# Recurrences over four steps in one unit of 512 columns: a two-layer graph kernel on one core

## The chip, the cores and the metric

The kernel runs on one NeuronCore of a Trainium2 chip. The metric is device time in microseconds (us) from the start of the launch to its end. Three runs of the kernel before took 775.75 to 776.27 us, median 775.83 us. Five engines work side by side, each on its own in-order list of instructions: PE multiplies matrices, ACT applies functions, DVE and POOL do elementwise arithmetic, SP starts the DMA transfers. They wait for each other on semaphores.

## What is computed

The input is 128 graphs of 128 nodes with 128 features. Layer 0 is a graph convolution (normalized adjacency, linear to 256, batch norm, ReLU, linear to 128, batch norm) with residual and layer norm. Layer 1 is two graph convolutions followed by recurrences, again with residual and layer norm. The recurrences matter here:

```
h = relu(adj @ (x @ Wg0 + bg0));  h = relu(adj @ (h @ Wg1 + bg1))
for p in 1, 2, 3, 4:
    nw = 128 // p                            # windows of p nodes each
    wins = h[:, :nw*p].reshape(B*nw, p, 128)
    h0 = c0 = 0
    for t in range(p):
        i, f, g, o = split(wins[:, t] @ Wih[p].T + h_t @ Whh[p].T + bias)
        c = sigmoid(f)*c + sigmoid(i)*tanh(g)
        h_t = sigmoid(o)*tanh(c)
    h[:, last node of each window] = h_t     # read by the next p
```

Each p reads what the p before it wrote, so one graph's recurrences are a chain of 1 + 2 + 3 + 4 steps.

## The kernel before

The first 146 us compute layer 0 up to its second batch norm; they are the same in both kernels. Then the 128 graphs are worked off in 8 groups of 16 graphs.

**Threads.** A group's work is split into two threads which run one group apart. Thread x does the two convolutions of group g+1 and its recurrences for p = 1 and 2; thread y does the recurrences for p = 3 and 4 of group g, and its final norm. A third strand, w, does the first layer norm of the group after that. One pass over all three is a turn: one turn FIRST, six turns LOOP (g = 1 to 6), one turn LAST, in which thread x also does p = 3 and 4 of the last group (marked `+`) after thread y has done those of the group before.

**Units.** A recurrence step is cut into units, named by p, step s and half c: `421` is p = 4, step 2, second half of the graphs. A unit of p = 4 has 8 graphs x 32 windows = 256 columns, one of p = 3 has 336, those of p = 1 and 2 have 512. For each unit:

- PE `input`: 3 matmuls (split precision) for each gate from the node values; `hidden`: 3 for each gate from the unit's last state. Steps s = 1 have three gates (i, g, o) and no `hidden`, the others four (f, i, g, o). So 9 or 12 matmuls each. Every matmul goes through the helper of L521.
- ACT `gates` (L792) from PSUM, `tanh` of the cell (L805), some `hi` (L832).
- DVE `c1` (L1015), `fc` = f*c (L1020), `ig` = i*g (L1025), `cell` (L1031), `h` (L1038), `hi` and `lo` (L1043, L1047), the 16-bit state in two parts. POOL does some `c1`, `fc`, `lo` (L1129, L1134, L1140) and the power -1/2 of the layer norms (L1124).

`hidden` of step s+1 waits for `hi`, and at its third matmul for `lo`, of step s of its half. `input` of the first step of the next p waits for `lo` of the last step. A thread has four PSUM banks, one for each gate, shared by its units in turn: `input` of a unit waits, gate by gate, until ACT has read that gate of the unit before.

**Order.** The order of every engine in the three turns is a table of names (`PE_FIRST`, `ACT_LOOP`, `DVE_LAST` and so on); the table `AWAY` says which `c1`, `fc`, `lo` run on POOL, which `hi`, `apply1`, `apply2` on ACT. `agg1`, `lin1`, `lin2`, `agg2` are the two convolutions (`Lagg1`, `Llin1`, `Llin2` their low parts on DVE), `yT`, `norm1`, `sum1`, `stats1`, `moments1`, `apply1` the first layer norm, `norm2` to `apply2` the final one. The last digit is the chunk of 4 graphs, or the half; stage `d` of `moments` is the power on POOL.

Of the kernel before, what the change touches and what calls it, by code (L numbers as in the profile page):

```python
# [92 lines left out]
def gate_no(u, q):  # L93
# [14 lines left out]
    agg1.0 agg1.1 agg1.2 agg1.3 input.310 input.311 input.320 lin1.0 lin1.1 hidden.320 norm1.0 input.321 norm1.1
    hidden.321 lin2.0 lin2.1 input.330 hidden.330 lin1.2 agg2.0 input.331 hidden.331 lin1.3 norm1.2 input.410
    lin2.2 agg2.1 input.411 norm1.3 input.420 lin2.3 agg2.2 hidden.420 agg2.3 input.421 hidden.421 input.110  # L110
    input.430 hidden.430 input.111 input.431 hidden.431 input.112 input.113 input.440 hidden.440 input.210
# [2 lines left out]
    agg1.0 agg1.1 input.310 agg1.2 agg1.3 input.311 input.320 lin1.0 lin1.1 lin1.2 lin2.0 hidden.320 lin2.1 lin1.3
    agg2.0 lin2.2 agg2.1 lin2.3 input.321 agg2.2 agg2.3 hidden.321 input.110 input.111 input.112 input.330
    hidden.330 input.113 input.210 input.331 hidden.331 input.211 input.220 input.410 hidden.220 input.411
    input.221 hidden.221 input.420 hidden.420 input.310+ input.421 hidden.421 input.311+ input.320+ hidden.320+
    input.430 hidden.430 input.321+ hidden.321+ input.431 hidden.431 input.330+ hidden.330+ input.331+ hidden.331+
    input.440 hidden.440 input.410+ input.441 input.411+ hidden.441 input.420+ hidden.420+ norm2.0 input.421+
    hidden.421+ norm2.1 input.430+ hidden.430+ norm2.2 input.431+ norm2.3 hidden.431+ input.440+ hidden.440+  # L120
    input.441+ hidden.441+ norm2.0+ norm2.1+ norm2.2+ norm2.3+"""
ACT_FIRST = """
# [1070 lines left out]
```

## Time and profile before

| | |
|---|---|
| runs | 775.75, 775.83, 776.27 us |
| profiled execution | 776.41 us, its span 774.50 us |
| PE, DVE, ACT, POOL busy | 742.4, 685.7, 645.8, 140.8 us |
| matmuls and weight loads | 5287 each |
| turn FIRST (146.2 to 203.0) | 56.8 us |
| turns LOOP (203.0 to 650.4) | 73.3 to 75.6 us each |
| turn LAST (650.4 to the end) | 124.1 us |

How to read it: busy time is a sum over instructions. PE's matmuls overlap at their ends, so a matmul's own duration is longer than the distance to the next. What a stretch of PE costs is therefore read from start to start in the timeline. A square bracket behind a row of the timeline is the idle time before it and what ended it. For PE the idle time is what another engine costs; for the other engines it costs nothing by itself.

### The profile page before, as it was taken

To read this page: it belongs to the slowest core of one execution; us is meant where nothing else is said; L and a number is where in the kernel's file an instruction comes from. 1 tells how busy PE (TensorE), PEld (TensorE's weight loads), DVE (VectorE), ACT (ScalarE), POOL (GpSimd) and SP (SyncE) were. 2 spreads that over 40 slices of the span, in tenths; PEclk is the share of its full clock that TensorE was granted. 3 is DMA by queue.
4 is the path that set the end of the run, shared out by engine and by line. 5 is a ranking of instruction groups with operands and counts; after the bars stand their busy time and mean duration, and the time that the engine had idled before them with its cause. 6 is when DMAs were issued, how large, how long until landed. Compare 5 with 4: busy or idle time off the path is not lost.

```text
span 774.5 us, 15447 instructions
## 1 busy us (share of the span) xinstructions
PE 742.4 (96%) x5287; PEld 499.0 (64%) x5287; DVE 685.7 (89%) x1748; ACT 645.8 (83%) x1342; POOL 140.8 (18%) x119
## 2 busy tenths in 40 slices
PE   8999899988999999999999999999999999999993
PEld 7777444454577667766775676668666866656782
DVE  3999987788799999999999999999999999888698
ACT  3777699278889988988898989888988898798785
POOL 0000000021202330233023202410141133100123
PEclk9999999999999999999999999999999999999996
DMA  7343000110100030003000300030002000000002
GB/s 255 110 122 95 0 1 0 54 55 1 55 2 2 1 110 1 1 2 110 2 2 1 110 2 1 1 110 1 1 15 97 1 1 28 28 1 1 2 2 108
DMA packets 16050, 28.87 MB, mean 37 GB/s; under 512 B 2288, under 2 KB 3440, under 8 KB 15728
## 3 DMA queue, kind: packets, MB, share of 16 engines
q1 hardware_dynamic: 15984, 28.02, 11.1%
q8 instruction: 38, 0.62, 0.3%
q14 instruction: 28, 0.23, 0.1%
HBM read 19.62 MB, written 8.39 MB: 36 GB/s over the span
## 4 chain that ended last, share of the span: by engine, by line
PE 53%; DVE 21%; ACT 20%; issue 4%; POOL 1%; DVEq 0%; ACTq 0%; POOLq 0%
PE ps L521 52%; ACT gbuf_x L792 5%; ACT gbuf_y L792 5%; DVE z L1006 3%; ACT z L792 3%; DVE lst_y L977 3%; ACT gbuf_x L805 2%; DVE z L1091 2%; PE ps L682 2%; ACT z L818 1%; DVE cell_x L1031 1%; DVE gbuf_x L1025 1%; DVE gbuf_x L1020 1%; DVE gbuf_x L1038 1%; ACT z L805 1%
## 5 line engine op out<-in xcount | busy, mean ns | idle before, releaser
L521 PE MATMUL ps<-z,W 128*128 128x256 f16 (+2 forms) x1872 | 311.8, 319 | 6.6 <-DVE z L1047 6.1
L521 PEld LDWEIGHTS ps<-z,W 128*128 128x128 f16 x1872 | 178.7, 98 | 111.9 <-DVE z L1047 9.1
L792 ACT ACTIVATE gbuf_x<-ps,gbias 128x512 f32<-128x512 f32 (+2 forms) x194 | 119.7, 670 | 5.4 <-PE ps L521 5.3
L792 ACT ACTIVATE gbuf_y<-ps,gbias 128x256 f32<-128x256 f32 (+1 forms) x252 | 114.5, 502 | 8.8 <-PE ps L521 8.7
L521 PE MATMUL ps<-hst_y,W 128*128 128x256 f16 (+1 forms) x840 | 114.5, 286 | 0.0
L792 ACT ACTIVATE z<-ps,gbias 128x336 f32<-128x336 f32 (+2 forms) x178 | 92.1, 579 | 12.2 <-PE ps L521 11.8
L521 PEld LDWEIGHTS ps<-hst_y,W 128*128 128x128 f16 x840 | 81.7, 98 | 21.1 <-DVE hst_y L1047 0.5
L521 PE MATMUL ps<-hst_x,W 128*128 128x512 f16 (+2 forms) x312 | 60.6, 343 | 0.2 <-DVE hst_x L1047 0.2
L1124 POOL TENSOR_TENSOR lmv_x<-lmv_x,minus_half 128x8 f32<-128x8 f32 x16 | 28.5, 1783 | 167.8 <-DVE lmv_x L997 167.8
L521 PE MATMUL ps<-z,hst_x 128*128 (+1 forms) x128 | 55.2, 593 | 1.7 <-ACT z L777 1.7
L521 PE MATMUL ps<-gbuf_y,hst_x 128*128 128x512 f16 x219 | 52.5, 379 | 2.5 <-DVE gbuf_y L873 2.5
L873 DVE SCALAR_TENSOR_TENSOR z<-ps,z 128x512 f16<-128x512 f32 x64 | 43.2, 685 | 12.6 <-ACT z L835 7.1
L777 ACT ACTIVATE z<-z,bn x64 | 45.2, 800 | 4.8 <-DVE bn L927 4.8
L521 PEld LDWEIGHTS ps<-hst_x,W 128*128 128x128 f16 x312 | 30.3, 98 | 26.0 <-DVE hst_x L1047 0.5
L805 ACT ACTIVATE gbuf_x<-cell_x 128x512 f32<-128x512 f32 (+2 forms) x57 | 34.9, 613 | 14.1 <-DVE cell_x L1031 13.2
L747 ACT ACTIVATE z<-ps 128x1024 f32 (+1 forms) x32 | 32.8, 1024 | 16.2 <-PE ps L521 16.2
L1038 DVE SCALAR_TENSOR_TENSOR gbuf_x<-gbuf_x 128x512 f32<-128x512 f32 (+2 forms) x57 | 37.6, 660 | 9.6 <-ACT gbuf_x L805 7.6
L521 PEld LDWEIGHTS ps<-z,hst_x 128*128 128x128 f32 x128 | 24.2, 190 | 32.3 <-issue 30.9
L893 DVE BATCH_NORM_STATS2 hst_y<-z (+1 forms) x64 | 40.9, 681 | 0.0
L805 ACT ACTIVATE gbuf_y<-cell_y 128x256 f32<-128x256 f32 (+1 forms) x70 | 32.2, 460 | 9.4 <-DVE cell_y L1015 6.2
L809 ACT ACTIVATE yT<-z,bn 128x512 f32<-128x512 f32 x32 | 25.6, 829 | 13.5 <-DVE bn L927 13.3
L1124 POOL TENSOR_TENSOR lmv_y<-lmv_y,minus_half 128x8 f32<-128x8 f32 x16 | 28.7, 1791 | 43.6 <-DVE lmv_y L997 43.6
(156 smaller groups left out, 1379.6 us busy)
## 6 DMA issues: line engine op xcount, KB each, us to landing
...
```

Of the source, the lines that this page charges most:

```text
L521: return pe.matmul(o, w, m, start=start, stop=stop, skip_group_check=True)
L747: a(z[:, :, bass.ds(k * CH, CH)], ps[:, 2 + 2 * (i % 2):4 + 2 * (i % 2), :], ACT.Copy, scale=1.0 / WS).then_inc(z_cp, 1)
L777: a(at, at, ACT.Relu, bias=bn1[:, 3, h:h + 1], scale=bn1[:, 2, h:h + 1]).then_inc(r_act, 1)
L792: a(gate_buf(u, q), gate_bank(g, u, q), ACT.Tanh if q == "g" else ACT.Sigmoid, bias=gbias[:, at:at + 1], scale=scale).then_inc(g_a[t], 1)
L805: a(gate_buf(j, "i"), cell[t][:, j.c % 2, 0:j.n], ACT.Tanh).then_inc(tc_a[t], 1)
L809: a(yT[:, j % 2, :], z[:, 0, g * GC + j * CH:g * GC + (j + 1) * CH], ACT.Identity, bias=bn2[:, 3, 0:1], scale=bn2[:, 2, 0:1]).then_inc(yT_ ...
L873: return v.scalar_tensor_tensor(out=o, in0=full, scalar=scale, in1=high, op0=ALU.mult, op1=ALU.subtract)
L893: last = v.bn_stats(stats1[:, h, bass.ds(k, 1), :].rearrange("p a s -> p (a s)"), z[:, h, bass.ds(k * CH, CH)])
L977: last = v.bn_stats(lst[t][:, j * CB + b, :], y[:, b * P:(b + 1) * P])
L1006: last = v.tensor_scalar(o[:, at], y[:, at], lmv[t][:, g % 2, 5, k:k + 1], lmv[t][:, g % 2, 6, k:k + 1], ALU.mult, ALU.add)
L1038: v.scalar_tensor_tensor(out=gate_buf(u, "g"), in0=gate_buf(u, "o"), scalar=HS, in1=gate_buf(u, "i"), op0=ALU.mult, op1=ALU.mult).then_inc ...
L1124: gp.tensor_tensor(lmv[t][:, g % 2, 5, some], lmv[t][:, g % 2, 4, some], minus_half[:], ALU.pow).then_inc(rs_p[t], 1)
```

## The change

For thread y, each step of p = 4 becomes one unit of all 16 graphs, 512 columns, named `410`, `420`, `430`, `440`; the units `411` to `441` are gone from it. Thread x in the last turn keeps its eight units of 256 (`410+` to `441+`). `input.410` now waits for both halves of p = 3, `norm2` for `lo.440`. All order tables are new, and `AWAY` moves some operations between engines.

```diff
-Y_PLAN = [(p, s, c, HALF * c, HALF) for p in (3, 4) for s in range(1, p + 1) for c in range(2)]
+XY_PLAN = [(p, s, c, HALF * c, HALF) for p in (3, 4) for s in range(1, p + 1) for c in range(2)]
+Y_PLAN = XY_PLAN[:2 * 3] + [(4, s, 0, 0, GB) for s in range(1, 5)]
...
-X_LAST = lstm_units("x", X_PLAN + Y_PLAN)[0]
+X_LAST = lstm_units("x", X_PLAN + XY_PLAN)[0]
...
 PE_LOOP = """
...
-    input.441 hidden.441 input.211 norm2.0 norm2.1 input.220 hidden.220 norm2.2 input.221 hidden.221 norm2.3"""
...
+    input.113 input.440 input.210 hidden.440 input.211 input.220 hidden.220 norm2.0 norm2.1 input.221 norm2.2
+    hidden.221 norm2.3"""
...
-    "c1": {"p": {"110", "311", "311+"}},
-    "fc": {"p": {"320", "320+", "321+", "440+", "441"}},
...
-    "lo": {"p": {"210", "220", "420", "420+", "421+", "430", "441", "441+"}},
+    "c1": {"p": {"110", "310"}},
+    "fc": {"p": {"221", "320", "320+", "321", "321+", "330", "330+", "331", "440+"}},
...
+    "lo": {"p": {"220", "311+", "321+", "330", "410+", "421+", "441+"}},
...
-    "apply1": {"a": {1, 3}},
+    "apply1": {"a": {1}},
...
         def windows(hp, u, t):
 
+            if u.nb == GB:
+                return by_time(hp)[:, :, t:t + u.p * (u.nw - 1) + 1:u.p, :]
             return by_time(hp)[:, u.c, t:t + u.p * (u.nw - 1) + 1:u.p, :]
...
         def folded(ap, u):
+            if u.nb == GB:
+                return ap.rearrange("p (r w b) -> p r w b", w=u.nw, b=BI)
             return ap.rearrange("p (w b) -> p w b", b=u.nb)
...
                 elif u.p == 4 and u.s == 1:
-                    pe.wait_ge(*done("lo", lo_s, g, unit(3, 3, u.c, t)))
+                    if u.nb == GB:
+                        pe.wait_ge(*done("lo", lo_s, g, unit(3, 3, 0, t)))
+                        pe.wait_ge(*done("lo", lo_s, g, unit(3, 3, 1, t)))
+                    else:
+                        pe.wait_ge(*done("lo", lo_s, g, unit(3, 3, u.c, t)))
...
-                            pe.wait_ge(g_a[t], gate_count(g, unit(4, 4, 1, t), BANK_GATE[j]))
+                            pe.wait_ge(g_a[t], gate_count(g, unit(4, 4, 0, t), BANK_GATE[j]))
```

PE in a LOOP turn, from `hidden.420` to the end of the recurrences for p = 4. Before (`ps<-z,W` is an input product, 128x512 x9 one of p = 1, `hst_y,W` a hidden product of thread y, `adjh,z` a piece of the second convolution):

```order
L521 MATMUL ps<-hst_y,W 128x256 x12
L521 MATMUL ps<-adjh,z 128x128 x12
L521 MATMUL ps<-z,W 128x256 x12
L521 MATMUL ps<-hst_y,W 128x256 x12
L521 MATMUL ps<-z,W 128x512 x9
L521 MATMUL ps<-z,W 128x256 x12
L521 MATMUL ps<-hst_y,W 128x256 x12
L521 MATMUL ps<-z,W 128x512 x9
L521 MATMUL ps<-z,W 128x256 x12
L521 MATMUL ps<-hst_y,W 128x256 x12
L521 MATMUL ps<-z,W 128x512 x18
L521 MATMUL ps<-z,W 128x256 x12
```

After, from `hidden.420` on:

```order
L518 MATMUL ps<-hst_y,W 128x512 x12
L518 MATMUL ps<-z,W 128x512 x30
L518 MATMUL ps<-hst_y,W 128x512 x12
L518 MATMUL ps<-z,W 128x512 x30
L518 MATMUL ps<-hst_y,W 128x512 x12
L518 MATMUL ps<-z,W 128x512 x21
L518 MATMUL ps<-hst_x,W 128x512 x12
L518 MATMUL ps<-idh,z 128x128 x16
L518 MATMUL ps<-z,W 128x512 x12
```

The pairs of 256-column products have become single products of 512. Between one hidden product of p = 4 and the next there now stand an input product of p = 1 or 2 (9), the input product of the next step (12), and again one of p = 1 or 2 (9).

POOL in a LOOP turn, from `c1` of p = 3 to the `lo` or `fc` of the last units of p = 2. Before (`lmv_x`, `lmv_y` are the powers of the first and the final norm, `z<-gbuf_x,z 128x64x8` is `lo.220`):

```order
L1129 TENSOR_TENSOR cell_y<-gbuf_y 128x336
L1134 TENSOR_TENSOR z<-z,cell_y 128x336
L1124 TENSOR_TENSOR lmv_x<-lmv_x,minus_half 128x8
L1140 TENSOR_TENSOR hst_y<-z,hst_y 128x256
L1129 TENSOR_TENSOR cell_x<-gbuf_x 128x512
L1140 TENSOR_TENSOR hst_y<-gbuf_y,hst_y 128x256
L1134 TENSOR_TENSOR gbuf_y<-gbuf_y,cell_y 128x256
L1124 TENSOR_TENSOR lmv_x<-lmv_x,minus_half 128x8
L1140 TENSOR_TENSOR hst_x<-gbuf_x,hst_x 128x512
L1140 TENSOR_TENSOR z<-gbuf_y,z 128x32x8
L1124 TENSOR_TENSOR lmv_y<-lmv_y,minus_half 128x8
L1140 TENSOR_TENSOR z<-gbuf_x,z 128x64x8
```

After:

```order
L1130 TENSOR_TENSOR cell_y<-gbuf_y 128x336
L1135 TENSOR_TENSOR z<-z,cell_y 128x336
L1135 TENSOR_TENSOR gbuf_y<-gbuf_y,cell_y 128x336 x2
L1135 TENSOR_TENSOR z<-z,cell_y 128x336
L1141 TENSOR_TENSOR z<-gbuf_y,z 128x42x8
L1125 TENSOR_TENSOR lmv_x<-lmv_x,minus_half 128x8
L1130 TENSOR_TENSOR cell_x<-gbuf_x 128x512
L1125 TENSOR_TENSOR lmv_x<-lmv_x,minus_half 128x8
L1141 TENSOR_TENSOR z<-gbuf_x,z 128x64x8
L1125 TENSOR_TENSOR lmv_y<-lmv_y,minus_half 128x8
L1135 TENSOR_TENSOR gbuf_x<-gbuf_x,cell_x 128x512
```

The low parts of p = 4 and of `210` have left POOL; the products f*c of p = 3 have come to it, and `fc.221` (`gbuf_x<-gbuf_x,cell_x 128x512`), which now stands behind `lo.220` and the power of the final norm.

ACT at the end of a LOOP turn, from the gates of `220` to the tanh of `221`. Before (`z<-z,lmv_x` is `apply1`, `z<-z,lmv_y` is `apply2`, `z<-gbuf_x 128x64x8` is `hi.220`):

```order
L792 ACTIVATE gbuf_x<-ps,gbias 128x512 x4
L818 ACTIVATE z<-z,lmv_x 128x128 x4
L805 ACTIVATE gbuf_x<-cell_x 128x512
L792 ACTIVATE gbuf_x<-ps,gbias 128x512 x3
L832 ACTIVATE z<-gbuf_x 128x64x8
L826 ACTIVATE z<-z,lmv_y 128x128 x4
L792 ACTIVATE gbuf_x<-ps,gbias 128x512
L805 ACTIVATE gbuf_x<-cell_x 128x512
```

After:

```order
L793 ACTIVATE gbuf_x<-ps,gbias 128x512 x4
L806 ACTIVATE gbuf_x<-cell_x 128x512
L833 ACTIVATE z<-gbuf_x 128x64x8
L793 ACTIVATE gbuf_x<-ps,gbias 128x512 x4
L827 ACTIVATE z<-z,lmv_y 128x128 x4
L806 ACTIVATE gbuf_x<-cell_x 128x512
```

`hi.220` has moved ahead of the gates of `221`, the last gate (o) of `221` ahead of `apply2`, and `apply1` away.

## Rows read from the trace of the kernel before

**Rows 1.** The page, busy time by engine (share of the span), instructions.

```profile
PE 742.4 (96%) x5287; PEld 499.0 (64%) x5287; DVE 685.7 (89%) x1748; ACT 645.8 (83%) x1342; POOL 140.8 (18%) x119
```

**Rows 2.** PE by turn: stretch, its length, busy (instructions), clock, DMA share, GB/s.

```profile
203.00:276.26 73.26, 73.25 (x576) 1.00 0.02 5
276.26:350.88 74.62, 73.78 (x577) 1.00 0.08 29
350.88:426.51 75.63, 73.78 (x577) 1.00 0.08 29
```

**Rows 3.** Timeline of PE in the sixth LOOP turn: start, length, instructions.

```profile
619.03 1.47 PE L521 MATMUL ps<-hst_y,W 128*128 128x256 f16 x12
620.34 3.42 PE L521 MATMUL ps<-z,W 128*128 128x512 f16 x21
...
641.66 2.75 PE L521 MATMUL ps<-hst_x,W 128*128 128x512 f16 x12
644.25 0.66 PE L521 MATMUL ps<-idh,z 128*128 128x128 f16 x8
```

**Rows 4.** Groups by shape, PE: count, busy us, mean ns, idle before.

```profile
L521 PE MATMUL ps<-hst_y,W 128*128 128x256 f16 x504 | 61.9, 273 | 0.0
L521 PE MATMUL ps<-hst_x,W 128*128 128x512 f16 x192 | 44.1, 379 | 0.0
```

**Rows 5.** Groups by shape, ACT, DVE and POOL.

```profile
L792 ACT ACTIVATE gbuf_x<-ps,gbias 128x512 f32<-128x512 f32 x160 | 104.7, 705 | 2.0 <-PE ps L521 1.9
L792 ACT ACTIVATE gbuf_y<-ps,gbias 128x256 f32<-128x256 f32 x154 | 67.6, 477 | 1.4 <-PE ps L521 1.3
L805 ACT ACTIVATE gbuf_x<-cell_x 128x512 f32<-128x512 f32 x48 | 30.9, 643 | 9.2 <-DVE cell_x L1031 8.9 <-DVE cell_x L1015 0.2 <-POOL cell_x L1129 0.2
L1038 DVE SCALAR_TENSOR_TENSOR gbuf_x<-gbuf_x 128x512 f32<-128x512 f32 x48 | 33.4, 695 | 5.3 <-ACT gbuf_x L805 3.9
L1129 POOL TENSOR_TENSOR cell_x<-gbuf_x 128x512 f32<-128x512 f32 x8 | 10.9, 1360 | 33.4 <-ACT gbuf_x L792 33.4
L1124 POOL TENSOR_TENSOR lmv_y<-lmv_y,minus_half 128x8 f32<-128x8 f32 x16 | 28.7, 1791 | 43.6 <-DVE lmv_y L997 43.6
```

**Rows 6.** Timeline around the start of the fifth LOOP turn (501.19), several engines.

```profile
492.42 2.75 PE L521 MATMUL ps<-hst_x,W 128*128 128x512 f16 x12
500.92 0.63 ACT L832 ACTIVATE z<-gbuf_x 128x512 f16<-128x512 f32 x1
501.04 0.68 DVE L1020 TENSOR_TENSOR gbuf_x<-gbuf_x,cell_x 128x512 f32<-128x512 f32 x1
501.63 1.80 POOL L1140 TENSOR_TENSOR z<-gbuf_x,z 128x512 f16<-128x512 f32 x1 [1.50 <-ACT z L832]
503.82 0.67 DVE L1031 TENSOR_TENSOR cell_x<-gbuf_x 128x512 f32<-128x512 f32 x1
506.47 0.69 DVE L1047 TENSOR_TENSOR z<-gbuf_x,z 128x512 f16<-128x512 f32 x1
507.27 3.15 PE L521 MATMUL ps<-z,W 128*128 128x336 f16 x21 [0.72 <-DVE z L1047]
```

**Rows 7.** Timeline, the same place at the start of the third LOOP turn.

```profile
351.33 1.16 POOL L1140 TENSOR_TENSOR z<-gbuf_x,z 128x512 f16<-128x512 f32 x1 [1.50 <-ACT z L832]
351.35 1.17 DVE L999 TENSOR_TENSOR lmv_y<-lmv_y 128x8 f32<-128x8 f32 x1
```

**Rows 8.** Timeline of PE in turn FIRST: three of its seven waits.

```profile
164.01 1.16 PE L521 MATMUL ps<-adj_t,z 128*128 128x128 f32 x8 [0.57 <-DVE z L1006]
...
180.29 0.84 PE L521 MATMUL ps<-adjh,z 128*128 128x128 f16 x12 [0.75 <-DVE z L873]
...
189.00 6.38 PE L521 MATMUL ps<-z,W 128*128 128x512 f16 x21 [1.93 <-DVE z L1047]
```

**Rows 9.** Timeline of DVE after the last hidden product of turn LAST.

```profile
759.54 1.29 DVE L1091 TENSOR_TENSOR z<-ps,z 128x512 f32<-128x512 f32 x2
...
760.75 0.42 DVE L1038 SCALAR_TENSOR_TENSOR gbuf_x<-gbuf_x 128x256 f32<-128x256 f32 x1
```

More of the change, by code:

```diff
@@ L103 @@
 PE_FIRST = """
-    norm1.0- norm1.1- norm1.2- norm1.3- warm.9 warm.9 agg1.0 agg1.1 lin1.0 lin1.1 norm1.0 agg1.2 lin2.0 agg1.3
-    norm1.1 agg2.0 lin1.2 lin2.1 input.110 agg2.1 norm1.2 lin1.3 lin2.2 norm1.3 input.111 lin2.3 agg2.2 agg2.3
+    norm1.0- norm1.1- norm1.2- norm1.3- warm.9 warm.9 agg1.0 agg1.1 lin1.0 lin1.1 agg1.2 norm1.0 agg1.3 lin2.0
+    norm1.1 lin1.2 lin2.1 lin1.3 norm1.2 agg2.0 agg2.1 norm1.3 lin2.2 input.110 lin2.3 agg2.2 input.111 agg2.3
     input.112 input.113 input.210 input.211 input.220 hidden.220 input.221 hidden.221"""
@@ L107 @@
 PE_LOOP = """
[L108 to L111, printed above, removed]
-    input.441 hidden.441 input.211 norm2.0 norm2.1 input.220 hidden.220 norm2.2 input.221 hidden.221 norm2.3"""
@@ L113 @@
-PE_LAST = """
[L114 to L121, printed above, removed]
@@ new lines @@
+ACT_FIRST = """
+    yT.0- yT.1- yT.2- yT.3- apply1.1- yT.0 agg1.0 agg1.1 yT.1 lin1.0 lin1.1 agg1.2 agg1.3 yT.2 lin2.0 lin1.2 yT.3
+    lin2.1 lin1.3 agg2.0 agg2.1 lin2.2 gates.110.igo lin2.3 tanh.110 agg2.2 gates.111.igo agg2.3 tanh.111
+    gates.112.igo gates.113.ig tanh.112 gates.113.o tanh.113 hi.112 hi.113 gates.210.igo tanh.210 gates.211.igo
+    tanh.211 gates.220.figo apply1.1 tanh.220 gates.221.figo hi.220 tanh.221"""
+ACT_LOOP = """
+    gates.310.igo agg1.0 gates.311.igo agg1.1 tanh.310 agg1.2 agg1.3 lin1.0 yT.0 gates.320.f lin1.1 tanh.311
+    gates.320.igo lin1.2 yT.1 gates.321.fi tanh.320 gates.321.g yT.2 gates.321.o hi.320 tanh.321 gates.330.fig yT.3
+    lin2.0 tanh.330 gates.330.o lin2.1 lin1.3 gates.331.figo hi.330 tanh.331 lin2.2 hi.331 agg2.0 lin2.3 agg2.1
+    gates.410.igo agg2.2 tanh.410 agg2.3 apply1.1 hi.410 gates.110.i gates.420.f gates.110.g gates.420.i
+    gates.110.o gates.420.g gates.111.ig tanh.110 gates.420.o gates.111.o tanh.420 tanh.111 hi.420 gates.112.ig
+    gates.430.fig gates.112.o tanh.112 gates.430.o gates.113.ig tanh.430 hi.112 tanh.113 gates.113.o gates.210.ig
+    hi.113 gates.210.o gates.440.fig tanh.210 gates.211.i gates.440.o gates.211.go tanh.440 tanh.211 hi.440
+    gates.220.figo tanh.220 hi.220 gates.221.figo apply2.0 tanh.221 apply2.1"""
@@ L200 @@
-    moments2.0.d fc.440+ moments2.1.d lo.441+ moments2.0+.d moments2.1+.d"""
+    c1.310 fc.320 fc.321 c1.110 fc.330 fc.331 lo.330 fc.221 lo.220 lo.311+ fc.320+ fc.321+ lo.321+ fc.330+ lo.410+
+    lo.421+ moments2.0.d fc.440+ moments2.1.d lo.441+ moments2.0+.d moments2.1+.d"""
 AWAY = {
-    "c1": {"p": {"110", "311", "311+"}},
-    "fc": {"p": {"320", "320+", "321+", "440+", "441"}},
-    "hi": {"a": {"113", "210", "220", "320", "321", "321+", "330+", "331", "411+", "420+", "421", "421+", "430", "431", "431+", "440", "441", "441+"}},
@@ L711, in turn_c @@
                         t = "x" if late(g) else "y"
-                        pe.wait_ge(*done("lo", lo_s, g, unit(4, 4, j // 2, t)))
+                        pe.wait_ge(*done("lo", lo_s, g, unit(4, 4, j // 2 if late(g) else 0, t)))
                         if late(g):
```

124 lines of the change are left out of this document (56 added, 68 removed), and 3 rows, old and new, of the table AWAY.

## The prediction

> **What bounds the kernel now.** I read the busy times first, then PE turn by turn, then PE's timeline with its idle brackets, and last the places where PE waits. PE is busy 742.4 of 774.5 us [rows 1], so the question is where the other 32 us lie and whether the change can reach them. In the first LOOP turn PE is busy 73.25 of 73.26 us; in the following ones 73.78 of 74.62 [rows 2]. The same instructions run in both, but the first has no waiting group ahead of it. So a turn costs 73.26 us of pure streaming and 74.62 - 73.26 = 1.36 us for the passage from one group to the next; one passage cost 1.0 us more (75.63). Inside a turn PE waits for nobody. DVE and ACT have 10 to 17% to spare [rows 1]: work taken from them shortens nothing there by itself. What the change can reach is the streaming itself, six passages (6 x 1.36 + 1.0 = 9.2 us), turn FIRST and turn LAST.
>
> **Streaming.** Per group, p = 4 has 45 input and 36 hidden products for each half: 162 matmuls of 256 columns become 81 of 512. This holds for seven groups, 567 matmuls fewer; the eighth stays. Twelve of 256 columns take 620.34 - 619.03 = 1.31 us from start to start, 109.2 ns each; twelve of 512 take 644.25 - 641.66 = 2.59 us, 215.8 ns each [rows 3]. A pair saves 2 x 109.2 - 215.8 = 2.6 ns, in all 567 x 2.6 ns = **-1.5 us**. By busy time it would look larger: 61.9 us / 504 = 122.8 and 44.1 / 192 = 229.7 ns [rows 4], 15.9 ns a pair, 9.0 us. But a group's busy time contains the overlapping end of each block, 1.47 us shown for a block that is followed after 1.31 [rows 3]. I take the start-to-start value and keep 9.0 as the other end.
>
> The rows show a fixed cost of about 2.6 ns a matmul. The Trainium skill (TensorEngine Tiling (Array Packing), section Instruction Overhead) speaks of about 60 cycles for each matmul; read as a cost on top of the columns, at the granted 2.4 GHz, that is an estimate of 25 ns, and 567 of them would give back 14 us. The start-to-start distance here speaks against that reading.
>
> **ACT, DVE, POOL.** Two gate activations of 477 ns become one of 705 [rows 5], likewise for the tanh and the DVE operations, so these engines get lighter in every turn. I cost this at nothing: PE's streaming covers it. What covers the new unit's own latency is the point. After a hidden product of 512 columns its state takes gate, i*g, cell, tanh, h and hi: with about 0.7 us for each ACT or DVE operation [rows 5], six of them, 4.1 us if nobody is in the way. In thread x, whose steps of p = 2 have 512 columns already, it took from 492.42 + 2.59 = 495.01 to 500.92 + 0.63 = 501.55, 6.5 us, with a norm's statistics queued between [rows 6]. Under it PE now has 9 + 12 + 9 matmuls, 30 x 215.8 ns = 6.5 us. So the cover holds even at the upper end. At the start of p = 4 it is thinner: between `input.410` and `hidden.420` stand a piece of convolution (0.67 us), 12 and 9 matmuls, 5.2 us, and ACT has an `apply1` of some 1.6 us ahead of `hi.410`; and `input.211` follows `lo.113` closely. I take **0** for new waits inside a turn, with 0.5 us for each of seven groups, 3.5 us, as the upper end; below nothing is excluded, since PE has no wait there to lose.
>
> **The passage between groups**, counted from the end of `hidden.221` (500.69; call it T). Before: ACT's `hi.220` ran at T + 0.2, POOL's `lo.220` T + 0.9 to 2.7, DVE's `fc.221` at T + 0.35, `cell.221` at T + 3.1, the last `lo` ended at T + 6.5, and PE's second input product of p = 3 started at T + 6.6 after an idle 0.72 [rows 6]. The rest of the 1.36 us lies in the `agg1` products ahead of it, the last of which needs the o gate of `221`, queued behind an `apply2` on ACT, and in the first `lin1`. After: the o gate comes ahead of `apply2`, so the wait of `agg1` goes; of the 0.64 us that 1.36 leaves beside the 0.72 I give it half, 0.35 us rounded up. What is late next is `lo.221` as before. DVE loses `apply1` (1.1 us) and `fc.221` (0.68) from that chain, but `fc.221` now waits on POOL behind `lo.220` and a power. `hidden.220` ends 1.0 us earlier ahead of T than it did (one norm product more stands between), and `hi.220` is no longer behind three gates of `221` (3 x 0.7 us at most, [rows 5]): it ends near T - 2.0 in place of T + 0.9. Then `lo.220` (1.2 to 1.8, [rows 6, 7]) ends at T - 0.8 to T - 0.2, the power (1.8) at T + 1.0 to 1.6, `fc.221` (1.36, [rows 5]) at T + 2.4 to 3.0, and `cell.221` starts there, 0.7 to 0.1 us earlier than before. Between no gain and 0.7 I take 0.35, the size of the o gate's wait: 6 x 0.35 = **-2.1 us**. The ends: all of it, -9.2 us; or, if `hi.220` is not earlier at all, `fc.221` ends 1.8 + 1.8 + 1.36 = 5.0 us after 501.6, at 506.6, and `cell.221` comes 2.8 us later than at 503.82: 6 x 2.8, +17 us.
>
> One thing the trace shows of POOL and DVE: at the start of the third LOOP turn a 128x8 operation of DVE, begun 0.02 us after a `lo` of POOL, took 1.17 us, just the POOL operation's 1.16 [rows 7]; in the next passages the same `lo` of POOL took 1.80 us instead [rows 6]. One of the two stands still. The Trainium skill (SBUF — State Buffer, section SBUF: two separate sides) has it as an exclusive lock: whoever begins first holds the shared port for the whole instruction. The rows agree. It speaks against the change, which puts four f*c of p = 3 and `fc.221` on POOL. By the rows one such block costs up to 1.1 us where it hits the passage, and that is the 1.0 us of turn 75.63; I leave it in as it was.
>
> **Turn FIRST.** Seven waits of PE, 0.36 to 1.93 us, 5.3 us in all; three of them are in [rows 8]. The second `agg1` pair waits for an `apply1`, which the new DVE order puts ahead of the low parts (about 0.85 us earlier); the fourth `agg2` waited 0.75 us directly behind its `lin2` and now has an input product of 9 matmuls between; the wait for `lo.113` (1.93) stays, some 0.3 us shorter. That is 1.9, I take **-2.0 us** (ends: -4, if most go, and +1, if moved waits replace them).
>
> **Turn LAST.** Thread x's own p = 4 now runs nearly alone at the end. `input.411+` follows `hidden.331+` after 9 matmuls of 109 ns and three norm products of 0.5 us, 2.4 us, while the state of `331+` needs gate, i*g, cell, tanh, h, hi and lo of about 0.5 us each, 3.5 to 4: a new wait of about +1.3 us. Against it, behind the last hidden product DVE did two sums (1.2 us) before `h.441+` [rows 9]; one of them now stands behind it: -0.6; and less of the final norm of thread y competes there: -0.5. Sum **+0.2 us** (ends -2 and +3).
>
> **Sum.** 776.41 - 1.5 - 2.1 - 2.0 + 0.2 = 771.0 for the profiled execution, which is 0.58 above the median of the runs; against the median 770.4 us.
>
> **Rivals.**
> - *The new turn end is paced by POOL.* The deciding point is when `hi.220` ends: later than about T - 1.2, and `fc.221` on POOL becomes the last before `cell.221`. For it speaks that POOL's durations stretch (1.16 to 1.80); against it, the order of ACT. If it is 1.6 us late at each passage, 6 x 1.6 = 9.6 in place of the 2.1 gained: 776.41 - 1.5 - 2.0 + 0.2 + 9.6, less 0.58, is 782 us. Chance 0.15.
> - *Given back.* PE reaches the passage earlier and waits there longer, since its end is set by DVE's chain (statistics, `apply2`, low part), and new waits of turn LAST eat the gain of FIRST. Then only the streaming's 1.5 us at most remain: 775 us. For it: the first `lin1` of a turn already follows DVE closely. Chance 0.17.
> - *The matmul's fixed cost is what busy time says*, 15.9 ns a pair: another 7.5 us, 763 us. Against it: the start-to-start distances. Chance 0.04. With the 14 us by which the Trainium skill's 60 cycles were read above (TensorEngine Tiling (Array Packing), Instruction Overhead) it would be some 758 us.
> - *The forecast*: 770.4 us, its own range 767.5 to 773.5. Chance 0.64.
>
> **Numbers.** About 0.2%, 1.6 us, is what a measurement of this kernel can tell from no change. Faster: 0.64 + 0.04, and a little of the second rival, 0.70. Same: 0.15. Slower: 0.15. The range that should hold the time 8 times in 10 goes from 766.5 to 777 us: the forecast, the second rival, and new waits inside the turns.
>
> **What would show it.** Streaming: the blocks of 12 hidden products of thread y start 2.59 us apart from what follows, and a LOOP turn without its passage takes 73.0 us. Passage: turns of about 74.1 us; `fc.221` on POOL ends before or with the statistics; the o gate of `221` comes ahead of `apply2`. Inside: no idle bracket ahead of `hidden.420` to `hidden.440` and `input.211`. FIRST ends at about 201. LAST has a wait ahead of `input.411+`. It would be wrong if PE shows idle brackets that name `hi` or `lo` of 512 columns inside the turns, or if LOOP turns are 75 us or longer.

## The result and the profile after

The changed kernel takes 782.38 us (median of 6 runs, 782.01 to 783.61) against 775.77 us in 6 runs of the kernel before: a ratio of 1.0091, 95% interval 1.0080 to 1.0101. It is slower; the forecast was 770.4 us. Its profiled execution took 782.44 us, span 780.7.

The page's busy row, to be read against [rows 1]:

```profile
PE 740.6 (95%) x4720; PEld 443.5 (57%) x4720; DVE 683.9 (88%) x1639; ACT 619.8 (79%) x1162; POOL 133.6 (17%) x121
```

567 matmuls fewer, PE busy 1.8 us less, the span 6.2 us longer: the time went into idle stretches. PE by turn (the columns of [rows 2]):

```profile
200.31:273.31 73.00, 73.00 (x495) 1.00 0.02 5
273.31:350.40 77.09, 74.76 (x497) 0.98 0.08 28
350.40:426.33 75.93, 73.40 (x496) 1.00 0.09 29
...
502.11:579.18 77.07, 74.75 (x496) 0.98 0.08 28
...
654.97:780.70 125.73, 109.09 (x788) 0.96 0.07 26
```

FIRST ends at 200.31 instead of 203.00 (-2.7). The first LOOP turn, which has no waiting group ahead of it, takes 73.00 instead of 73.26 (-0.26). The other five take 381.66 instead of 374.16 (+7.5), and LAST 125.73 instead of 124.08 (+1.65). The loss lies in the turns that begin with a passage.

PE's timeline, five places:

```profile
238.18 2.75 PE L518 MATMUL ps<-hst_y,W 128*128 128x512 f16 x12
240.77 1.46 PE L518 MATMUL ps<-z,W 128*128 128x512 f16 x6
...
433.71 3.15 PE L518 MATMUL ps<-z,W 128*128 128x336 f16 x21 [2.31 <-DVE z L1048]
...
509.50 4.83 PE L518 MATMUL ps<-z,W 128*128 128x336 f16 x21 [2.32 <-DVE z L1048]
...
662.35 3.17 PE L518 MATMUL ps<-z,W 128*128 128x336 f16 x21 [1.92 <-DVE z L1048]
...
743.92 1.27 PE L518 MATMUL ps<-z,W 128*128 128x256 f16 x9 [0.46 <-DVE z L1048]
```

A hidden product of 512 columns takes 2.59 us from start to start, as in [rows 3]. The second input product of p = 3 now waits 2.31 to 2.33 us in each of the five passages between LOOP turns, where it waited 0.72 [rows 6], and 1.92 us in the passage to LAST. In two of the five (the row at 509.50, with 4.83 instead of 3.15 us, is one) the same 21 matmuls also run slower. The clock there, by stretches of the timeline:

```profile
508.00:509.50 1.50, 0.00 (x0) 1.00 0.32 119
509.50:510.00 0.50, 0.50 (x4) 1.00 0.40 152
...
510.50:511.50 1.00, 1.00 (x6) 0.50 0.09 23
...
513.50:514.50 1.00, 1.00 (x7) 0.81 1.00 260
```

After the idle 2.32 us PE starts at the full 2.4 GHz, is granted 0.50 (1.2 GHz) about a microsecond later, and gets the upper level back 3 us after that. It costs 1.3 us a time (turns of 77.07 and 77.09 us against 75.78 to 75.93).

The same passage on the other engines (the columns of [rows 6]); `hidden.221` ends at 501.62, which is T here:

```profile
499.28 0.63 ACT L833 ACTIVATE z<-gbuf_x 128x512 f16<-128x512 f32 x1 [0.83 <-DVE gbuf_x L1039]
...
499.99 1.16 POOL L1141 TENSOR_TENSOR z<-gbuf_x,z 128x512 f16<-128x512 f32 x1 [27.90 <-ACT z L833]
500.07 1.11 DVE L988 TENSOR_TENSOR lmv_y<-lst_y 128x8 f32<-128x8 f32 x1
...
502.30 1.64 POOL L1125 TENSOR_TENSOR lmv_y<-lmv_y,minus_half 128x8 f32<-128x8 f32 x1 [1.15 <-DVE lmv_y L998]
...
503.89 1.28 POOL L1135 TENSOR_TENSOR gbuf_x<-gbuf_x,cell_x 128x512 f32<-128x512 f32 x1
504.16 1.03 DVE L1000 TENSOR_TENSOR lmv_y<-lmv_y 128x8 f32<-128x8 f32 x1
505.12 0.86 DVE L978 BATCH_NORM_STATS2 lst_y<-z 128x6 f32<-128x128 f32 x4
505.23 1.65 ACT L827 ACTIVATE z<-z,lmv_y 128x128 f32<-128x128 f32 x4 [2.72 <-DVE lmv_y L1000]
...
505.90 0.67 DVE L1032 TENSOR_TENSOR cell_x<-gbuf_x 128x512 f32<-128x512 f32 x1
...
506.78 0.61 ACT L806 ACTIVATE gbuf_x<-cell_x 128x512 f32<-128x512 f32 x1
...
508.68 0.69 DVE L1048 TENSOR_TENSOR z<-gbuf_x,z 128x512 f16<-128x512 f32 x1
508.84 1.38 ACT L793 ACTIVATE gbuf_y<-ps,gbias 128x336 f32<-128x336 f32 x3
```

Three things hold the last states back. DVE's first moment (500.07) takes 1.11 us beside POOL's `lo.220`, its last one (504.16) 1.03 us beside `fc.221`; the operations of this size that start with no POOL multiplication or subtraction beside them take 0.15 to 0.17 us. `cell.221` (505.90, T + 4.3; before T + 3.1) stands behind a statistic of the final norm. And `tanh.221` (506.78) stands on ACT behind `apply2.0`, which waits for that last moment. Two chains of work (arms) then end together: `lo.221` at T + 7.75, and the first gate of `310`, whose activation starts at T + 7.2 behind `apply2.1`. PE's second input product needs both.

### The profile page after: what moved, and what is told of

It is laid out like the page before. It is cut to its first block, busy times and chain, and to the rows that moved or that the text cites. A ratio compares the mean times of both kernels' runs of the same rounds, so it can differ in the third digit from the quotient of the medians.

```text
span 780.7 us, 13942 instructions
## 1 busy us (share of the span) xinstructions
PE 740.6 (95%) x4720; PEld 443.5 (57%) x4720; DVE 683.9 (88%) x1639; ACT 619.8 (79%) x1162; POOL 133.6 (17%) x121
## 4 chain that ended last, share of the span: by engine, by line
PE 52%; DVE 34%; ACT 9%; issue 4%; POOL 1%; DVEq 0%; ACTq 0%; POOLq 0%
PE ps L518 51%; DVE z L1007 4%; DVE gbuf_x L1039 4%; ACT gbuf_x L793 3%; DVE z L1048 3%; DVE lst_y L978 3%; DVE z L1092 2%; DVE cell_x L1016 2%; DVE cell_y L1032 2%; ACT gbuf_y L793 2%; PE ps L683 2%; DVE z L1039 1%; ACT z L827 1%; DVE gbuf_x L1026 1%; DVE hst_x L1048 1%
## 5 line engine op out<-in xcount | busy, mean ns | idle before, releaser
L518 PE MATMUL ps<-z,W 128*128 128x512 f16 (+2 forms) x1557 | 306.7, 351 | 16.5 <-DVE z L1048 15.8
L518 PEld LDWEIGHTS ps<-z,W 128*128 128x128 f16 x1557 | 149.1, 98 | 154.6 <-DVE z L1048 21.4
L793 ACT ACTIVATE gbuf_y<-ps,gbias 128x336 f32<-128x336 f32 (+1 forms) x175 | 98.1, 605 | 18.8 <-PE ps L518 18.5
L518 PE MATMUL ps<-hst_y,W 128*128 128x336 f16 (+1 forms) x588 | 110.8, 337 | 0.0
L793 ACT ACTIVATE z<-ps,gbias 128x336 f32<-128x336 f32 (+2 forms) x150 | 83.3, 612 | 2.8 <-PE ps L518 2.0
L518 PEld LDWEIGHTS ps<-hst_y,W 128*128 128x128 f16 x588 | 56.5, 98 | 47.3 <-DVE hst_y L1048 4.6
L827 ACT ACTIVATE z<-z,lmv_y 128x128 f32<-128x128 f32 x64 | 26.0, 480 | 18.4 <-DVE lmv_y L1000 18.4
L1141 POOL TENSOR_TENSOR z<-gbuf_x,z 128x512 f16<-128x512 f32 (+1 forms) x9 | 10.0, 1111 | 171.4 <-ACT z L833 171.4
L518 PEld LDWEIGHTS ps<-cell_y,gbuf_y 128*128 128x128 f32 x256 | 33.4, 191 | 4.3
```

The source lines that it names most:

```text
L518: return pe.matmul(o, w, m, start=start, stop=stop, skip_group_check=True)
L793: a(gate_buf(u, q), gate_bank(g, u, q), ACT.Tanh if q == "g" else ACT.Sigmoid, bias=gbias[:, at:at + 1], scale=scale).then_inc(g_a[t], 1)
L827: last = a(x1[:, g % 3, at], x1[:, g % 3, at], ACT.Identity, bias=lmv["y"][:, g % 2, 6, k:k + 1], scale=lmv["y"][:, g % 2, 5, k:k + 1])
```

## The experiments

Two theories at first. **POOL theory**: `fc.221` on POOL, behind `lo.220` and the power, makes `cell.221` late. **NORM theory**: the two norm products that now come behind `hidden.220` pull the final norm's sums, statistics and moments into the passage, ahead of the last states on DVE and ACT. Ratios are to the kernel before, measured beside each, with 95% intervals; its median there was 775.05 to 778.37 us, so differences of a few us between runs of different sessions are read from the traces too.

**f*c of 221 back on DVE** (`e_fc_back`), in the changed kernel, all turns:

```diff
-    lo.220 moments2.0.d fc.221 moments2.1.d          (POOL_LOOP)
+    lo.220 moments2.0.d moments2.1.d
-    moments2.0.c stats2.2 ig.221 ...                 (DVE_LOOP)
+    moments2.0.c stats2.2 fc.221 ig.221 ...
```

> The changed kernel with one product put back: f*c of unit 221 on DVE (ahead of its i*g) in place of POOL, in all turns. In the changed kernel PE waits 2.3 us at each of the six passages between groups, 0.7 before. POOL theory (cell.221 waits for f*c, which waits on POOL behind lo.220 and a power, and the two POOL products hold up DVE for 1.0 us each): the passage loses at least 1.2 us, the time falls by 7 us or more, to 775 or less. NORM theory (one large unit ends later, so the final norm's first two products come behind hidden.220, and their sums and statistics fill DVE just when it should make the last states): DVE gets 0.6 us more work and loses one block of 0.9, so little moves, 780 to 783 us, and the passage stays above 2 us.

Measured: 779.77 us, ratio 1.0062 (1.0045 to 1.0078). PE's timeline, two passages:

```profile
280.28 3.15 PE L517 MATMUL ps<-z,W 128*128 128x336 f16 x21 [2.04 <-DVE z L1047]
...
582.48 4.83 PE L517 MATMUL ps<-z,W 128*128 128x336 f16 x21 [2.04 <-DVE z L1047]
```

The wait goes from 2.32 to 2.04 us, and one slow stretch is left of two. POOL's product is worth 2.6 of the 6.6 us (2.2 by the two ratios), about half of them by the clock. The wait itself stays, as the NORM theory had it.

**The same move in the kernel before** (`e_fc_pool`): `fc.221` from DVE to POOL behind `lo.220`, nothing else.

> The kernel before with that one product (f*c of 221) moved from DVE to POOL behind lo.220, nothing else. POOL theory: cell.221 starts near 505.0 in place of 503.8, about 1.1 us later at each of six passages, +6.5 us: 782 us. NORM theory: DVE's chain gets 0.6 us shorter, POOL's product is hidden or nearly: 774 to 777 us.

Measured: 781.58 us, ratio 1.0076 (1.0057 to 1.0095). The first two passages:

```profile
210.56 4.84 PE L521 MATMUL ps<-z,W 128*128 128x336 f16 x21 [2.45 <-DVE z L1047]
...
286.98 3.15 PE L521 MATMUL ps<-z,W 128*128 128x336 f16 x21 [1.38 <-DVE z L1047]
```

The sum is what the POOL theory said, but not its parts: in its trace 4.3 us fall on the first LOOP turn (77.5 us), since FIRST's `fc.221` moved too, and 1.6 on LAST, and the LOOP turns between are only 0.35 us longer (75.0; one, 75.63 before, is shorter). The total alone would have misled.

**The norm late in the kernel before** (`e_norm_late`): units of 256 kept, `norm2.0` and `norm2.1` behind `hidden.220` as after the change, the sums and statistics moved with them.

```diff
-    input.211 norm2.0 norm2.1 input.220 hidden.220 norm2.2
+    input.211 input.220 hidden.220 norm2.0 norm2.1 norm2.2
```

> The kernel before, its units of 256 columns kept, with the first two products of the final norm moved on PE from ahead of input.220 to behind hidden.220, and their sums, statistics and moments on DVE to the place where the changed kernel has them. NORM theory: the passage grows by 1.3 us or more as in the changed kernel, six times, 783 us or more. POOL theory: POOL's list is that of before, nothing or little moves, 775 to 778 us.

Measured: 803.72 us, ratio 1.0365 (1.0348 to 1.0383).

```profile
283.90 1.16 PE L521 MATMUL ps<-adj_t,z 128*128 128x128 f32 x8 [3.27 <-ACT gbuf_x L792]
```

The late norm costs 28.7 us here, four times what the change does. But here the place is `agg1.3`: the o gate of `221` stands on ACT behind `apply2.0`, an order that the change had put right. So it shows the mechanism (what waits for the norm's moments holds up PE), not its size in the changed kernel.

**Filling the wait** (`e_fill`): the changed kernel, with 14 repeats of the first matmul of `input.310`, so that PE is not idle before `input.311`.

```diff
+FILL = 14
...
+                    if t == "y" and u.k == 0 and q == "i" and g > 0:
+                        for _ in range(FILL):
+                            mm(o, w[0], x[0], True, False)
```

> The changed kernel with 14 useless repeats of the first matmul of the first input product of p = 3 (2.0 us), just ahead of the place where PE waits for lo.221. In the trace of the changed kernel the granted clock is half for about 3 us behind that wait in two of the six passages, and these two turns are 1.3 us longer (77.1 against 75.8). If the halved clock is what makes them longer: all turns 75.8, no halved clock, 2.6 us less, about 780 us. If something else does, 782 us or, where the repeats hold up the first gates, more. Both theories on the passage leave its 2.3 us as waiting or repeats together.

Measured: 779.88 us, ratio 1.0061 (1.0045 to 1.0078).

```profile
508.14 3.15 PE L519 MATMUL ps<-z,W 128*128 128x336 f16 x21 [0.32 <-DVE z L1052]
```

No slow stretch is left in any passage; the turns with a passage take 75.8 to 75.9 us. The lower clock is about 2.5 us of the loss, and it came with the idle time.

**tanh ahead of apply2.0** (`e_tanh_first`), one swap on ACT in the changed kernel:

```diff
-    gates.221.figo apply2.0 tanh.221 apply2.1
+    gates.221.figo tanh.221 apply2.0 apply2.1
```

> The changed kernel with one swap on ACT: tanh.221 ahead of apply2.0. If ACT's order alone holds the last states back, the full 1.65 us of apply2.0 goes out of the chain: wait 2.3 to 0.7, 770 to 773 us. NORM theory with DVE as the longer arm: cell.221 ends on DVE 0.2 us before tanh.221 starts now, so 0.2 us a passage, 780 to 782 us by that alone, 2 us less if the stretches at half clock go with it. POOL theory: the same 0.2 us.

Measured: 796.42 us, ratio 1.0244 (1.0206 to 1.0282). The times expected were all wrong. The passage at T = 430.48, rows of ACT, DVE and PE:

```profile
436.01 3.17 ACT L827 ACTIVATE z<-z,lmv_y 128x128 f32<-128x128 f32 x8
439.08 1.37 ACT L793 ACTIVATE gbuf_y<-ps,gbias 128x336 f32<-128x336 f32 x3
...
437.40 0.69 DVE L1048 TENSOR_TENSOR z<-gbuf_x,z 128x512 f16<-128x512 f32 x1
...
439.75 4.83 PE L518 MATMUL ps<-z,W 128*128 128x336 f16 x21 [3.69 <-ACT gbuf_y L793]
```

`lo.221` ends 0.15 us earlier (T + 7.6; 0.2 were expected of that arm), but PE now waits for ACT: both `apply2` stand between `tanh.221` and the gates of `310`, which must be read before `input.311` may overwrite their banks. They start at T + 8.6 in place of T + 7.2. The passage has two arms, and I had seen only the one that the trace names.

**The end of the turn reordered** (`e_chain_first`): the last states ahead of the rest of the final norm, whose end goes into the next turn (`-` marks work of the group before).

```diff
-    ... moments2.0.c stats2.2 ig.221 sum2.3 moments2.0.e stats2.3 cell.221 moments2.1.a ... h.221
-    hi.221 lo.221 moments2.1.e apply2.2 apply2.3
+    ... fc.221 stats2.1 ig.221 moments2.0.a cell.221 moments2.0.b sum2.2
+    moments2.0.c sum2.3 h.221 hi.221 lo.221 stats2.2 moments2.0.e stats2.3 moments2.1.a ...
-    gates.221.figo apply2.0 tanh.221 apply2.1
+    gates.221.figo tanh.221
```

> The changed kernel with the end of a turn put in another order: f*c of 221 is on DVE; cell.221, h.221, hi.221 and lo.221 come ahead of the last statistics and of the second half's moments; the power of the second half, its last product and all four products apply2 of the final norm move into the next turn, behind the first state of p = 3. The same work is done. NORM theory (the last states stand behind the final norm's work on DVE and ACT): the last lo ends 2 us earlier or more, PE's wait ahead of input.311 goes from 2.3 to 0 to 0.7 us, no stretch at half clock, turns of 73.0 to 74.2 us, 764 to 770 us. POOL theory: no more than the changed kernel with f*c back on DVE gave (779.8; lo.220 on POOL still stops DVE for 0.9 us): wait 1.5 to 2.0, 776 to 780 us. If the moved work is late in the next turn instead, the wait ahead of input.311 goes and new ones stand within the first 15 us of the turn, at hidden.320 or lin1.

Measured: 820.80 us, ratio 1.0566 (1.0530 to 1.0601).

```profile
441.63 3.79 PE L517 MATMUL ps<-adj_t,z 128*128 128x128 f32 x32
445.26 4.47 PE L517 MATMUL ps<-z,W 128*128 128x336 f16 x30
...
466.64 0.58 PE L517 MATMUL ps<-bias_x,bias_w 128*128 128x512 f16 x1 [4.76 <-DVE z L1053]
```

The passage is repaired: `input.310`, `311` and `320` follow `agg1` without a wait, so the NORM theory was right about what held them, but not about the time. There are new waits of 1.3, 0.7 and 0.7 us from 10 us into the turn on, and 25 us into it one of 4.8 to 5.2 us for `sum1` (L1053).

**The same with lo.220 on DVE** (`e_chain_lo`), and both `apply2` of ACT a little later:

> As the run with the reordered end of turn, and lo.220 on DVE in place of POOL; the two apply2 of ACT stand later in the next turn (behind the fourth agg1 copy and behind the gates of 320). NORM theory: within 1 us a turn of the run without this, 763 to 771 us: what was lost to the block of DVE by POOL (0.9 us a turn) is about what lo.220 costs on DVE (0.7). POOL theory: here for the first time POOL is out of the passage, so this one alone gets the wait below 0.7 us, and the run without it stays at 776 to 780 us.

Measured: 817.38 us, ratio 1.0528 (1.0492 to 1.0563). No wait in the passage here either: POOL's `lo.220` did not matter to it. The 763 to 771 us expected did not come. What `sum1` waits for stands in the queue of SyncE (SP), and on DVE:

```profile
450.18 9.07 SPq L501 DMA_DIRECT2D out_dram<-z  x4
459.30 1.86 SPq L496 DMA_DIRECT2D z<-in_xn_dram  x4
...
462.15 0.69 DVE L1052 TENSOR_TENSOR z<-ps,z 128x512 f32<-128x512 f32 x1 [3.26 <-DMA z<-in_xn_dram]
```

The loads of the next group's input are issued behind the stores of the final norm. Storing later made the loads late, 459.30 in a turn that began at 439.37. In the changed kernel the loads start 10.7 us into the turn (512.80) and nobody waits for them.

**The kernel before, reordered** (`e_chain_before`):

> The kernel before, units of 256 columns and all, with its end of turn in the order of the reordered run: last states ahead of the last statistics, moments and apply2 of the final norm. It tells what the larger unit is worth once the passage is in the same order. NORM theory: here too the passage gets shorter (wait 0.72 to 0 to 0.3, and the o gate of 221 comes ahead of apply2.0), 768 to 773 us, and the reordered kernel with the large unit is then 2 to 5 us faster than this one (streaming 1.5, turn FIRST 2.7, less LAST 1.6). POOL theory: the kernel before has no f*c on POOL, so nothing to gain: 775 to 777 us.

Measured: 814.42 us, ratio 1.0484 (1.0448 to 1.0520): the late loads again (waits of 3.0 us for `sum1`), and up to 2.0 us at `agg1` for `apply1.2`, which I had put too late. The 768 to 773 us expected did not come.

**Loads ahead of the stores** (`e_chain_sp`, on `e_chain_lo`):

```diff
                 load(g + 1)
-                store(g - 1)
-            store(GROUPS - 2)
+                if g > 1:
+                    store(g - 2)
+            store(GROUPS - 3)
+            store(GROUPS - 2)
```

> The reordered end of turn with lo.220 on DVE as before, and in SyncE's queue the loads of the input of the group after next no longer stand behind the stores of the final norm that now ends in the next turn (store(g-2) in place of store(g-1) behind load(g+1)). LOAD theory (the reorder did repair the passage, and the 4.9 us that PE then waited 20 us into the turn, for sums whose input had not been loaded, came from that queue): those waits go; left are the two of 0.7 us ahead of input.321 and norm1.0, turns of 74.4 us, 768 to 773 us. If the late sums came from DVE's or ACT's own load (rival), the wait of 4.9 us stays and the time is 810 us or more.

Measured: 791.18 us, ratio 1.0178 (1.0150 to 1.0205).

```profile
443.68 1.47 PE L518 MATMUL ps<-z,W 128*128 128x336 f16 x9 [0.69 <-ACT z L793]
445.85 0.66 PE L683 MATMUL ps<-cst,yT 128*128 128x128 f32 x4 [0.70 <-DVE z L1078]
450.20 0.38 PE L518 MATMUL ps<-bias_x,bias_w 128*128 128x512 f16 x1 [1.55 <-DVE z L1054]
```

26 us come back: the wait for `sum1` goes from 4.9 to 1.55 us, a turn from 81.8 to 76.7. The other 1.7 us of a turn are the clock: in `e_chain_lo` it was granted at 0.50 for some 3 us behind that wait, here it stays at 1.00. So the LOAD theory had the cause right; it had expected 768 to 773 us, with no wait left there. The 1.55 us and the two of 0.7 us are ACT and DVE busy with the moved work. `lo.220` on DVE also holds up the first LOOP turn by 2.3 us and LAST by 2.1.

**That queue order alone in the changed kernel** (`e_sp_after`):

> The changed kernel with that change of SyncE's queue alone. LOAD theory: PE never waited for a load there, so 781 to 784 us as without it, wait ahead of input.311 2.3 us. Rival (the late loads already cost the changed kernel something by contention of transfers with PE or DVE in the first 10 us of a turn): 775 to 779 us.

Measured: 782.36 us, ratio 1.0063 (1.0038 to 1.0087; the kernel before took 777.78 beside it), the same time as without it. Late loads are no part of the change's loss.

**Second layout** (`e_chain_two`): the first half's moments ahead of `fc.221`, `apply2.0` behind `tanh.221`, `apply2.3` behind `stats1.0`.

> The reordered end of turn with that queue, second layout: first half's statistics and moments ahead of f*c of 221, so that ACT's apply2.0 fits between tanh.221 and the gates of 310; second half's moments, apply2.1 and apply2.2 in idle stretches of the first 10 us of the next turn, apply2.3 behind stats1.0. NORM theory (it was the final norm's work ahead of the last states on DVE and ACT): no wait ahead of input.311, none or up to 0.5 us within the turn, turns of 73.0 to 73.6 us, 763 to 768 us: faster than both kernels. If DVE and ACT have no room left for the moved work, waits of 1 us or more stand in the first 25 us of the turn, and it is 770 us or more.

Measured: 790.04 us, ratio 1.0165 (1.0135 to 1.0195). No wait in the passage, but 0.69 us at `input.321`, 0.3 and 0.6 at `lin2`, turns of 75.8 to 76.1 us (in the profiled execution, 786.59 us, the fastest of six). `lo.220` is still on DVE, which again costs the first LOOP turn 2.3 us and LAST 2.1.

**The kernel before, reordered, with the loads first** (`e_before_sp`):

> The kernel before (units of 256) with the end of turn reordered, apply1.2 at its old place, and the same change of SyncE's queue. By the NORM theory turns of 73.3 to 74.0 us, 768 to 772 us. The difference to the reordered kernels with the large unit then is what the large unit is worth by itself: streaming 1.5 and turn FIRST 2.7, less 1.6 of turn LAST, about 3 us faster with the large unit.

Measured: 779.65 us, ratio 1.0037 (1.0021 to 1.0053).

```profile
506.73 3.15 PE L523 MATMUL ps<-z,W 128*128 128x336 f16 x21 [0.41 <-DVE z L1049]
...
515.20 1.46 PE L523 MATMUL ps<-z,W 128*128 128x336 f16 x9 [0.93 <-ACT z L794]
```

Its passage shrinks too (0.72 to 0.41), and 0.93 us come back at `input.321`. With units of 256 this layout does not pay; 768 to 772 us were expected.

**Third layout** (`e_chain_three`, on the changed kernel): `fc.221` on DVE, `lo.220` on POOL, the moved work where the trace shows idle time; on PE in LAST, `agg1.1` ahead of `input.310`.

```diff
+    ... Lagg1.3 stats2.2- stats2.3- h.311 ...                    (DVE_LOOP, start)
+    ... apply1.0 moments1.1.c moments2.1-.e apply2.2- apply2.3- ig.420 ...
+    ... agg1.3 apply2.0- lin1.0 ... lin2.1 apply2.1- lin1.3 ...   (ACT_LOOP)
```

> Third layout of the reordered end of turn on the changed kernel (f*c of 221 on DVE, lo.220 on POOL, SyncE's loads ahead of the stores): the final norm's first half is summed and counted beside the last states; its second half is counted (stats2.2, stats2.3) in DVE's idle 1.7 us behind Lagg1.3 of the next turn, its moments and its two products apply2.2, apply2.3 come 30 to 45 us into the turn, where the large units leave DVE 2.8 us idle, and ACT's apply2.0 and apply2.1 in the idle stretches ahead of lin1.0 and of lin1.3. NORM theory (the passage's loss is an order that can be put right): no wait ahead of input.311 and under 0.3 us in the rest of a turn, turns of 73.1 to 73.6 us, LAST about 124 us, 764 to 769 us, faster than both kernels. ROOM theory (what the second layout showed: the moved work finds no room on ACT and DVE in the first 30 us of a turn, wherever it stands): waits of 0.2 to 0.7 us at input.321, lin2 and hidden.320 again, turns of 74.5 us or more, 773 us or more.

Measured: 774.02 us, ratio 0.9951 (0.9934 to 0.9968). The first LOOP turn is back (72.99 us), the others take 74.8:

```profile
436.25 1.46 PE L519 MATMUL ps<-z,W 128*128 128x336 f16 x9 [0.69 <-ACT z L794]
440.53 0.38 PE L519 MATMUL ps<-bias_x,bias_w 128*128 128x512 f16 x1 [0.24 <-DVE z L1055]
```

**Fourth layout** (`e_chain_four`): `apply2.0` ahead of `tanh.321`, `stats2.2` and `stats2.3` ahead of `Lagg1.0` and `Lagg1.1`, `lo.420` ahead of `h.111`.

> As the third layout, with the 1.75 us a turn that it still lost put right where its trace names them: ACT's apply2.0 ahead of tanh.321 (idle 1.4 us there) in place of ahead of lin1.0, where it made input.321 wait 0.69 us for the gates of 320; DVE's stats2.2 and stats2.3 ahead of Lagg1.0 and Lagg1.1, where DVE waits 1.5 and 1.1 us for ACT's copies; and h.420, lo.420 one place earlier, ahead of hi.110 and h.111. NORM theory: turns of 73.1 to 73.6 us in place of 74.8, 765 to 769 us. ROOM theory: turns stay at 74.3 us or more, 771 us or more.

Measured: 772.35 us (772.20 to 772.96), ratio 0.9943 (0.9927 to 0.9959), with the fifth the fastest of all. PE's timeline over a passage, and in p = 4:

```profile
422.77 3.79 PE L518 MATMUL ps<-adj_t,z 128*128 128x128 f32 x32
426.40 4.47 PE L518 MATMUL ps<-z,W 128*128 128x336 f16 x30
...
480.56 2.33 PE L518 MATMUL ps<-hst_y,W 128*128 128x512 f16 x10 [0.38 <-DVE hst_y L1048]
```

```profile
274.11:348.44 74.33, 73.80 (x496) 1.00 0.09 29
```

No wait is left in the first 20 us of the turn. The two products `apply2.2` and `apply2.3` ahead of `ig.420` make the states of p = 4 late: 0.38 us at `hidden.440`, smaller gaps before it.

**Fifth layout** (`e_chain_five`): `apply2.2` ahead of `ig.330`, only `apply2.3` ahead of `ig.420`, the second half's moments at the start of the turn.

> As the fourth layout, with DVE's two products of the final norm's second half taken apart: apply2.2 ahead of ig.330 (idle 0.8 us there), apply2.3 alone in the idle stretch ahead of ig.420 (2.8 us in the changed kernel), and the states of p = 4 back in their old order. The fourth layout still lost 0.1 to 0.4 us each at input.331, agg2.2, input.440 and hidden.440, the last two behind the 3 us of both products in one place. NORM theory (order alone): turns of 73.2 to 73.6 us in place of 74.3, 765 to 769 us. ROOM theory: 74.0 us or more a turn, 770 us or more.

Measured: 772.60 us, ratio 0.9937 (0.9917 to 0.9958). p = 4 has no wait any more, but `input.331` has one:

```profile
446.87 0.60 PE L519 MATMUL ps<-z,W 128*128 128x336 f16 x3 [0.91 <-ACT gbuf_y L794]
```

`apply2.2`, 1.58 us of DVE ahead of `ig.330` in each of these turns, made 0.9 us of waiting. Turns of 74.5 us.

In the third, fourth and fifth layout the wait was gone, as the NORM theory had it, but turns and times came out in the ranges of the ROOM theory: the moved work held PE up in every place that was tried.

## Why the forecast was wrong

**Streaming: right.** Forecast 2.6 ns a pair. The first LOOP turn has 81 pairs fewer and is 0.26 us shorter: 3.2 ns each. The two ends that I had kept apart (1.5 and 9.0 us in all) are decided: start-to-start distances, not busy time. The Trainium skill's cost of about 60 cycles for each matmul (TensorEngine Tiling (Array Packing), section Instruction Overhead), read as a cost on top of the columns an estimate of 25 ns, is not in this measurement.

**Inside the turns: right.** No new wait ahead of `hidden.420` to `hidden.440` or `input.211`.

**FIRST: the number right, in part by luck**, -2.7 against -2.0. Of it 1.7 us are the clock: behind the wait of 1.93 us [rows 8] the 21 products took 6.38 us in the profiled execution of before, with a granted clock down to 0.50, and take 4.69 behind 1.58 us now. The same wait of 1.93 us lowered it in `e_norm_late` too (6.38 us), but not in `e_fc_pool`, `e_chain_before` and `e_before_sp` (4.69 us each). The new order itself is worth 1.0 us; new waits of 0.42 and 0.29 us ahead of two input products take back part of the forecast gain.

**LAST: right apart from its passage.** The forecast wait of 1.3 us ahead of `input.411+` did not come; 0.46 stand ahead of `input.410+` and 0.30 ahead of `norm2.0` (745.48). The last wait for POOL fell from 2.41 to 1.83. Of the 1.65 us that LAST grew, 1.27 are its first waits: 0.22 + 1.92 + 0.20 against 0.30 + 0.56 + 0.21 before.

**The passage: wrong.** This is the step that failed: -2.1 us forecast. `cell.221` was to start 0.7 to 0.1 us earlier, and starts 1.2 later. In place of the -2.1 stand +7.5 in the five turns, plus the 1.3 that streaming takes off them (5 x 0.26), plus 1.27 in LAST: about +10.1 us, of which 2.5 are clock (`e_fill`). Against the forecast that is 12 us, all of its error (782.4 against 771.0 for the profiled execution; FIRST gave 0.7 back).

Where the working broke can be dated. `hi.220` ended at T - 1.7 and `lo.220` at T - 0.5, as put. The power was to follow at once and end by T + 1.6; it ended at T + 2.3, having waited 1.15 us for DVE's moments. I had counted what leaves DVE's chain (`apply1`, `fc.221`) and read the norm products that moved behind `hidden.220` only as time for `hi.220`. What hangs on them I did not move along: the first two sums ran from T - 10.9 before, and from T - 5.7 now, the first moment at T - 4.9 before and at T - 1.55 now, where it met `lo.220` on POOL. DVE before (T = 500.69), then after (T = 501.62):

```profile
489.84 1.28 DVE L1091 TENSOR_TENSOR z<-ps,z 128x512 f32<-128x512 f32 x2
...
495.75 0.17 DVE L987 TENSOR_TENSOR lmv_y<-lst_y 128x8 f32<-128x8 f32 x1
```

```profile
495.91 1.28 DVE L1092 TENSOR_TENSOR z<-ps,z 128x512 f32<-128x512 f32 x2
```

So the power, the last moment, `apply2.0` and through it `tanh.221` became the late arm. That this order is the cause is shown: with the last states first and the same work done (`e_chain_first` to `e_chain_five`) the wait of 2.3 us is gone from the passages between LOOP turns in every layout, and in the last three from the one to LAST too. How much of it is DVE's order and how much ACT's was not separated; ACT's alone does not do it (`e_tanh_first`). That the large unit as such is not the cause is shown by the fourth layout, which keeps it and is faster than the kernel before. Yet the gain forecast for the passage came in no layout: the fourth's passage costs 74.33 - 73.00 = 1.33 us, as the 1.36 of before. Its span is 3.6 us shorter: 2.6 in FIRST (1.7 of them the clock above) and 2.5 in the five turns, less 0.5 in the first LOOP turn and 1.0 in LAST.

**The rival paced by POOL** gave 782 us, and that number came out, by another way. Its deciding point (`hi.220` later than T - 1.2) did not occur. POOL's product was 2.6 us of the loss, and the block of DVE beside POOL, which I had priced at "up to 1.1 us" and left as it was, hit every passage twice.

**What stays open.** The best layout still loses 1.3 us a turn against the turn without a passage. Three placements moved this loss (`input.321`, p = 4, `input.331`) without taking it away. Whether a better place exists was not settled. What the large unit is worth with both passages equally well ordered was not measured either; the reordered kernels differ in layout.
